# Attention of a two-layer kernel: from a loop over token tiles to one unrolled plan of slots

### What does this kernel compute?

```python
def _L0_attn_ref(x, Wqkv, bqkv, Wo, bo):
    B, S, D = x.shape                       # 8, 512, 128; H = 16, hd = 8
    qkv = (x @ Wqkv.T + bqkv).reshape(B, H, S, 3 * hd)
    q, k, v = jnp.split(qkv, 3, axis=-1)
    scores = jnp.einsum('bhsd,bhtd->bhst', q, k) * (1.0 / math.sqrt(hd))
    vals = jnp.einsum('bhst,bhtd->bhsd', jax.nn.softmax(scores, axis=-1), v)
    return vals.reshape(B, S, D) @ Wo.T + bo

def _L0_ffn_ref(u, centroids, expert_biases, Wr, br, Ws, bs):
    s = jax.nn.softmax(jnp.einsum('bsd,ed->bse', u, centroids) + expert_biases, axis=-1)
    topk_vals, topk_idx = jax.lax.top_k(s, 2)
    g_topk = jnp.sum(jax.nn.one_hot(topk_idx, 16) * topk_vals[..., None], axis=-2)
    routed = jnp.einsum('bse,bseo->bso', g_topk, jnp.einsum('bsd,eod->bseo', u, Wr) + br)
    shared = (jnp.einsum('bsd,eod->bso', u, Ws) + jnp.sum(bs, axis=0)) / 2
    return u + routed + shared

xn = _layernorm(x)
x = x + _L0_attn_ref(xn, ...) * _silu(_L0_ffn_ref(xn, ...))
# ... the second layer: a state-space scan and a top-1 mixture of experts, not touched
```

### Which lines change?

The loop is replaced by one list of slots, unrolled on every engine: slot G does the maximum unit G and the exponential unit G - 26, and weighted values lag 31 slots; a sequence (four tiles) has 64 slots, and everything else has a slot of its own within the 64. The side work is done once per sequence on 128x512 operands instead of once per tile. A score pair has fixed row halves: MX reads rows 0 to 47 of QT and KT, EX rows 64 to 114. Q and K are computed transposed, biased and copied by ScalarE, split into bf16 parts by GpSimd, and laid into three ring buffers by transfers of 8 rows each (24 for the upper half of a pair of tiles, 6 for the lower half of QT, one copy for the lower half of KT), in an order in which the operands of MX and the stationary operand of EX are read with a stride of four elements. The experts are computed transposed, with the weights stationary and in two halves of 64 rows that go to two accumulators; their input is multiplied by the gate on GpSimd before the product, and the gates are written to memory and read back broadcast over the partitions. SiLU is done by a hyperbolic tangent. The first layer's result is transposed back at the end of each sequence.

```diff
+NTOP = 24
+NBOTTOM = 7
...
+RING = 3
+PAIR = 2 * P
+WIN = 64
+UNITS = TILES * NU
+LAGX = 26
+LAGV = 31
+NX = NE0 + 2
+LXP = (1, 5, 9, 13, 17, 18, 21, 25, 29, 33, 34, 37, 41, 45, 49, 50, 53, 57)
...
+        def woven(m, r0, r1, r, c):
+            return m[r0:r1, r, :].rearrange("p (c j x) -> p c j x", c=2, j=NJ)[:, c, :, :]
+
+        def plain(m, r0, r1, r):
+            return m[r0:r1, r, :].rearrange("p (j x) -> p j x", j=NJ)
...
-                    sp.dma_start(QT[HALF * q + SROW:HALF * q + AROW, :, :].rearrange("k h (c s) -> k (h c) s", c=NC),
-                                 nmT[:, :]).then_inc(nm_rows, 16)
-            pipeline(sp, stage)
...
+            def top_rows(pr, side, order):
+                r = pr % RING
+                wait(sp, split_step, 11 * (pr // 2) + (4, 11)[side])
+                for c in range(2):
+                    x0 = PAIR * (pr % 2) + P * c
+                    for n, part in enumerate(order):
+                        sp.dma_start(woven((QT, KT)[side], HD * n, HD * n + HD, r, c),
+                                     parts[:, side, part, x0:x0 + P]).then_inc(top_loaded[r], 16)
+
+            def query_rows(pr):
+                r, x0 = pr % RING, PAIR * (pr % 2)
+                if pr >= RING:
+                    sp.wait_ge(ex_psum, 2 * NU * (pr - 2))
+                top_rows(pr, 0, (0, 0, 1, 0, 1, 2))
+                sp.wait_ge(split_step, 11 * (pr // 2) + 7)
+                for n, part in enumerate((0, 0, 1, 0, 1, 2)):
+                    sp.dma_start(plain(QT, HALF + HD * n, HALF + HD * n + HD, r),
+                                 qparts[:, part, x0:x0 + PAIR]).then_inc(bottom_loaded[r], 16)
+
+            def key_rows(pr):
+                top_rows(pr, 1, (0, 1, 0, 2, 1, 0))
+
+            def key_copy(pr):
+                r = pr % RING
+                sp.wait_ge(top_loaded[r], NTOP * 16 * (pr // RING + 1))
+                sp.dma_start(KT[HALF:NMROW, r, :], KT[0:NROW, r, :]).then_inc(bottom_loaded[r], 16)
+
+            def gates_in(K, i):
+                n = 8 * K + i
+                if n >= 3:
+                    eo = 2 * ((n - 3) % 8) + 1
+                    sp.wait_ge(ff_psum, NX * ((n - 3) // 8) + eo + 2)
+                if i == 0:
+                    sp.wait_ge(gate_stored, 16 * K + 16)
+                sp.dma_start(xg[n % 3][:, :, :],
+                             gate_dram[K % 2, 2 * i:2 * i + 2, :].rearrange("e s -> (e s)").partition_broadcast(P))\
+                    .then_inc(gate_loaded[n % 3], 16)
+
+            for G in SLOTS:
+                k, l = divmod(G, WIN)
+                t = TPB * k + l // NU - 1
+                if l % NU == 4 and 0 <= t < TILES:
+                    sp.wait_ge(ms_emptied, filled("nm", t))
+                    for h in range(NH):
+                        x0 = P * (t % 2) + BLK * h
+                        sp.dma_start(plain(QT, NMROW, AROW, t // 2 % RING)[:, :, x0:x0 + BLK],
+                                     nmT[12 * h:12 * h + 12, :]).then_inc(nm_rows, 16)
+                if 0 <= k + 1 < B:
+                    if l == 30:
+                        query_rows(2 * k + 2)
+                    if l == 40:
+                        key_rows(2 * k + 2)
+                    if l == 46:
+                        key_copy(2 * k + 2)
+                    if l == 49:
+                        sp.wait_ge(ms_emptied, filled("gT", k + 1))
+                        sp.dma_start(gate_dram[(k + 1) % 2], gT[(k + 1) % 2][0:NE0, :]).then_inc(gate_stored, 16)
+                    if l in (50, 52, 56):
+                        gates_in(k + 1, (50, 52, 56).index(l))
+                    if l == 59:
+                        query_rows(2 * k + 3)
+                        key_rows(2 * k + 3)
+                if 0 <= k < B:
+                    if l == 2:
+                        key_copy(2 * k + 1)
+                    if l in (10, 18, 22, 30, 35):
+                        gates_in(k, 3 + (10, 18, 22, 30, 35).index(l))
...
+            def split(K, side, step):
+                n = 11 * K + (0, 7)[side] + step
+                f, (h, m, lo) = qs[side], (parts[:, side, part, :] for part in range(3))
...
+                    pool.tensor_copy(h, f[:, :]).then_inc(split_step, 1)
+                elif step == 1:
+                    pool.wait_ge(split_step, n)
+                    pool.tensor_tensor(f[:, :], f[:, :], h, ALU.subtract).then_inc(split_step, 1)
+                elif step == 2:
+                    pool.wait_ge(split_step, n)
+                    pool.tensor_copy(m, f[:, :]).then_inc(split_step, 1)
+                else:
+                    pool.wait_ge(split_step, n)
+                    pool.tensor_tensor(lo, f[:, :], m, ALU.subtract).then_inc(split_step, 1)
+
+            def unweave(K, part):
+                pool.wait_ge(split_step, 11 * K + 4)
+                pool.tensor_copy(qparts[:, part, :].rearrange("p (t h s) -> p t h s", t=TPB, h=NH),
+                                 parts[:, 0, part, :].rearrange("p (t s h) -> p t h s", t=TPB, h=NH)).then_inc(split_step, 1)
+
...
+            def gated_input(K, e):
+                n = 8 * K + e // 2
+                if e % 2 == 0:
+                    pool.wait_ge(gate_loaded[n % 3], 16 * (n // 3 + 1))
+                x = xg[n % 3][:, e % 2, :]
+                pool.tensor_tensor(x, x, xnT[K % 2][:, :], ALU.mult).then_inc(xg_ready, 1)
...
+                if 0 <= k + 2 < B and l == 56:
+                    normalize(k + 2)
...
+            def head(m, r0, r1, t, h):
+                return woven(m, r0, r1, t // 2 % RING, t % 2).rearrange("p j (s h) -> p (j s) h", h=NH)[:, :, h]
+
+            def max_unit(n):
+                t, u = divmod(n, NU)
+                h, c = divmod(u, NC)
+                if n % (2 * NU) == 0:
+                    loaded(top_loaded, t, NTOP)
+                wait(pe, mx_done, n - 1)
+                pe.matmul(MX[n % 2][:, :], head(QT, 0, NROW, t, h)[:, P * c:P * c + P], head(KT, 0, NROW, t, h),
+                          start=True, stop=True).then_inc(mx_psum, 1)
+
+            def exp_unit(n):
+                t, u = divmod(n, NU)
+                c, h = divmod(u, NH)
+                if n % (2 * NU) == 0:
+                    loaded(bottom_loaded, t, NBOTTOM)
+                if u == 0:
+                    pe.wait_ge(nm_rows, NH * 16 * (t + 1))
+                wait(pe, e_ready, n - 1)
+                x0 = P * (t % 2) + BLK * h
+                pe.matmul(EX[n % 2][:, :], head(KT, HALF, AROW, t, h)[:, P * c:P * c + P],
+                          plain(QT, HALF, AROW, t // 2 % RING)[:, :, x0:x0 + BLK],
+                          start=True, stop=True).then_inc(ex_psum, 1)
+
+            def expert(K, i):
+                if i == 0:
+                    wait(pe, ff_taken, 2 * K)
+                    pe.wait_ge(ms_emptied, filled("xT", K))
+                    w, x = w_sh[:, :], xnT[K % 2][:, :]
+                elif i <= NE0:
+                    pe.wait_ge(xg_ready, NE0 * K + i)
+                    w, x = w_r[:, i - 1, :], xg[(8 * K + (i - 1) // 2) % 3][:, (i - 1) % 2, :]
+                else:
+                    pe.matmul(FA[:, :], b_r64[:, :], gT[K % 2][:, :], start=False, stop=True).then_inc(ff_psum, 1)
+                    return
+                pe.matmul(FA[:, :], w[0:HALF], x[0:HALF], start=(i == 0), stop=False)
+                pe.matmul(FB[:, :], w[HALF:P], x[HALF:P], start=(i == 0), stop=(i == NE0)).then_inc(ff_psum, 1)
+
+            def weighted(a):
+                t, c = divmod(a, NC)
+                pe.wait_ge(e_ready, NH * a + NH)
+                if c == 0:
+                    pe.wait_ge(vp_ready, t + 1)
+                    wait(pe, ot_step, 2 * t - 1)
+                for h in range(NH):
+                    mm = pe.matmul(AV[BLK * h:BLK * h + BLK, :], vp[:, t % TPB, c, h, :], E[:, c % 2, h, :],
+                                   start=(c == 0), stop=(c == NC - 1), skip_group_check=True)
+                mm.then_inc(av_psum, 1)
+
...

...
+                for side, what, at in ((0, "q", 23), (1, "k", 27)):
+                    if nxt and l == at:
+                        pe.wait_ge(ms_emptied, filled(what, k + 1) - 1)
+                        pe.matmul(MS[:, :], w_qk[:, side, :], xnT[(k + 1) % 2][:, :], start=True,
+                                  stop=True).then_inc(ms_filled, 1)
...

...
+            for G in SLOTS:
+                k, l = divmod(G, WIN)
+                now, nxt, was = 0 <= k < B, 0 <= k + 1 < B, 0 <= k - 1 < B
+                if 0 <= G < UNITS:
+                    t, u = divmod(G, NU)
+                    dve.wait_ge(mx_psum, G + 1)
                     if u == 0:
-                        dve.wait_ge(out_step, t0 * OUT + 1)
-                        dve.reciprocal(rden[:, :], OT[:, :, HD]).then_inc(out_step, 1)
-                    elif u == 1:
```

More of the change, by code:

```diff
@@ L134, in build @@
         rden = sb("rden", [P, NJ])
[L135 to L157, removed]
+        vals = sb("vals", [P, TPB, NJ, HD])
```

(201 more changed lines are left out.)

627 lines of the change are left out of this document (169 added, 458 removed).

### Where does the old version spend its time?

One profiled execution on the slowest core, in us unless ns is written; L12 is line 12 of the kernel. 1 busy time (PEld: TensorE's weight loads), 2 busy tenths in 40 slices (PEclk: granted clock), 3 DMA queues, 4 the chain that ended last, 5 costly groups with the idle time before them and its releaser, 6 DMA issues.

```text
span 1128.0 us, 26971 instructions
## 1 busy us (share of the span) xinstructions
PE 928.8 (82%) x8234; PEld 527.3 (47%) x8234; DVE 831.8 (74%) x1823; ACT 730.5 (65%) x1791; POOL 557.5 (49%) x983
## 2 busy tenths in 40 slices
PE   0799999999999999999999998593477646888891
PEld 0344444444444444444444442281355434777681
DVE  5558888888888888888888885449889925444337
ACT  1258888878888788887888886343266543666452
POOL 3346646566465664656646562168336673122132
PEclk9969999999999999999999997567788967999996
DMA  7800000000000000000000000100000287788332
GB/s 211 134 1 2 2 1 1 0 1 0 0 1 0 1 0 0 1 0 1 0 0 1 0 1 1 11 0 0 1 1 0 69 223 186 206 245 235 97 94 74
DMA packets 82889, 51.00 MB, mean 45 GB/s; under 512 B 14601, under 2 KB 78242, under 8 KB 82722
## 3 DMA queue, kind: packets, MB, share of 16 engines
q1 hardware_dynamic: 80802, 46.30, 16.0%
q0 software_dynamic: 2048, 4.21, 1.0%
HBM read 39.26 MB, written 10.85 MB: 44 GB/s over the span
## 4 chain that ended last, share of the span: by engine, by line
PE 45%; DVE 21%; issue 14%; ACT 7%; DMA 6%; POOL 4%; DVEq 2%; SPq 1%; ACTq 0%; POOLq 0%
PE MX L796 9%; PE AV L813 7%; PE FF L832 6%; DMA Tt<-k_scratch 4%; DVE xn L1590 4%; POOL xs_scratch L745 3%; DVE nmax L1598 2%; ACT gsc L1199 2%; ACT E L1237 2%; PE EX L804 2%; PE AV L832 2%; DVE U L1784 2%; PE MA L852 2%; PE MX L1095 2%; PE MB L864 1%
## 5 line engine op out<-in xcount | busy, mean ns | idle before, releaser
L1598 DVE TENSOR_REDUCE nmax<-MX 128x1 f32<-128x512 f32 x512 | 343.0, 677 | 64.2 <-PE MX L796 59.3
L1237 ACT ACTIVATE E<-EX 128x512 f32<-128x512 f32 x512 | 300.6, 612 | 102.3 <-PE EX L804 100.3
L796 PE MATMUL MX<-KT,QT 48*128 48x512 bf16 x512 | 195.9, 393 | 11.6 <-DVE nmax L1598 5.4
L804 PE MATMUL EX<-QT,KT 51*128 51x512 bf16 x512 | 197.6, 396 | 3.3 <-DMA QT<-nmT 2.5
L622 POOL TENSOR_TENSOR gsc<-gsc 128x128 f32<-128x128 f32 (+3 forms) x160 | 172.2, 1076 | 10.0
L813 PE MATMUL AV<-E,vp 128*32 128x256 f32 x2048 | 161.3, 399 | 5.4 <-ACT E L1237 1.4
L832 PE MATMUL FF<-w_r,xnT 128*128 128x256 f32 x384 | 128.6, 431 | 0.0
L1199 ACT ACTIVATE gsc<-FF,g 128x128 f32<-128x128 f32 x384 | 109.4, 372 | 11.8 <-PE FF L832 11.7
L796 PEld LDWEIGHTS MX<-KT,QT 48*128 48x128 bf16 x512 | 47.4, 93 | 131.4 <-issue 74.0
L654 POOL CAST nm<-nmax 128x16 bf16<-128x16 f32 x32 | 6.3, 198 | 204.8 <-DVE nmax L1598 204.8
L994 PE MATMUL MX<-w_cv,hR 128*128 128x256 f32 x192 | 55.2, 430 | 39.3 <-DVE vgb L1780 39.2
(11 more groups left out here) (291 smaller groups left out, 1971.2 us busy)
## 6 DMA issues: line engine op xcount, KB each, us to landing
Tt<-k_scratch SPq DMA_DIRECT2D x16, 1024.0 KB, 8.6
eab<-ea_scratch SPq DMA_DIRECT2D x16, 512.0 KB
x_all<-in_x SPq DMA_DIRECT2D x4, 512.0 KB, 5.7
xs_scratch<-zeros SPq DMA_DIRECT2D x1, 2048.0 KB, 17.8
moe_scratch<-zeros SPq DMA_DIRECT2D x1, 2048.0 KB, 22.1
route_buf<-xs_scratch SPq DMA_DIRECT2D x8, 256.0 KB
U<-moe_scratch SPq DMA_DIRECT2D x8, 256.0 KB, 5.2
out<-fin SPq DMA_DIRECT2D x8, 256.0 KB, 2.3
```

Source lines behind the costliest of these rows:

```text
L796: pe.matmul(MX[u % 2][:, :], QT[HALF * q:HALF * q + SROW, h, P * c:P * c + P], KT[HALF * q:HALF * q + SROW, h, :], start=True, stop=True). ...
L804: pe.matmul(EX[u % 2][:, :], KT[HALF * p:HALF * p + AROW, h, P * c:P * c + P], QT[HALF * p:HALF * p + AROW, h, :], start=True, stop=True). ...
L1237: act.activation(E[:, c % 2, h, :], EX[u % 2][:, :], ACT.Exp, scale=float(HD) ** -0.5).then_inc(e_ready, 1)
L1598: dve.tensor_reduce(nmax[:, u:u + 1], MX[u % 2][:, :], AX.X, ALU.max, negate=True).then_inc(mx_done, 1)
```

### How long did it take before?

| | us |
|---|---|
| median of three runs | 1123.49 (1122.5 to 1124.11) |
| profiled execution | 1129.87, span 1128.0 |
| first score product MX | about 43 |
| first-layer attention and experts end | about 716 |
| busy over the span: PE, DVE, ACT, POOL | 928.8, 831.8, 730.5, 557.5 |

### What did the forecast say?

TensorE was taken to pace the kernel, three engines close behind. Start 57 us, 512 units at 0.93 us (476), stalls 40 and drain 27 gave 600 us; with 407 unchanged, 1007 us, between 940 and 1085 in eight of ten cases.

### Faster or slower?

Change in run time: +13.3%.

The kernel became slower: 1272.74 us (median of four runs, 1262.39 to 1276.76) against 1122.99 us, a ratio of 1.133 (95% interval 1.125 to 1.141).

The account below looks back on a forecast made before the run.

Parts of the forecast that it names:

- those stalls: SyncE's burst of 30 transfers holds up the rows of negated maxima, perhaps 5 us per sequence, 40 us in all.
- TensorE's own work per score unit: Attention loop: weighted values, experts, a score pair and small products give TensorE about 0.86 us a unit, an estimate.
- What bounded the kernel before: Middle stretch of 100 us: TensorE paces, busy 96.4, with VectorE 86.8, ScalarE 81.5, GpSimd 57.7; score pairs already overlap.
- ScalarE and VectorE would be relieved: Scalings, about 6 us of 20 us per tile, leave ScalarE; copies of Q and K leave ScalarE and VectorE.
- a gating product on GpSimd: GpSimd gets 16 gating products per sequence of about 1.27 us each, some 20 us of 64 units.
- 407 us follow the first layer: The rest of the kernel after attention stays as it was, at 407 us.
- The rival named in the prediction: Row transfers and strided score operands are dear: 0.7 us an issue, 1.3 us a unit, 1155 us; slower given 0.09.
- A unit was put at 0.93 us: Attention loop: each of 512 score units takes 0.93 us, 476 us in all, with stalls counted apart.
- a whole score pair was priced at 0.24: TensorE in the loop: a score pair, its halves overlapping, costs 0.24 us, part of 0.86 us a unit.
- The start and the drain: Around the attention loop: about 57 us before the first score and 27 us of drain.

### Why was the prediction wrong?

The forecast was 1007 us and faster; it became 1273 us, 13% slower. The main cause is the order in which SyncE issues its transfers. The change lays Q and K into place with 30 row transfers and one copy per pair of tiles, most of them in bursts that stand ahead of the transfers of the negated maxima, for which the next score product waits. With these same issues only put into other slots the kernel took 1171.15 us instead of 1272.74: 102 of the 150 us, and TensorE's wait for the maxima fell from 102.1 to about 17.5 us. Two terms of the forecast failed most: those stalls, and TensorE's own work per score unit, which keeps even the kernel without most of the stalls far above 1007 us.

Point by point, by terms of the sum:

- **What bounded the kernel before** was read rightly: TensorE paced it, and the score pairs already ran side by side. It was also right that ScalarE and VectorE would be relieved (by 191 and 165 us of busy time), that a gating product on GpSimd takes 1.27 us (measured 1.275) and that 407 us follow the first layer (measured 412).
- **The stalls were foreseen and sized too small**: 5 us per sequence, 40 us in all, against 102. The step that failed priced a row transfer at the 0.43 us that SyncE took for whole-matrix loads; each took 0.65 us. A burst of 30 so lasts 20 us, not 13, and the maxima, nine slots after its start, were ready 10 us before SyncE reached them. The other wait of a sequence, behind 18 row transfers, was overlooked; there the maxima lose some 5 us on SyncE and 5 us more until they have landed, behind the rows and the two 512 KB reads of the gates in flight. The rival named in the prediction had the price, 0.7 us an issue, and expected it to act through the sum of the issues. It acts through their order: the run with all issues kept but spread loses 85 us of the wait. Issuing the maxima from ScalarE instead also takes the waits away, but brought only 27 us (1245.83 us), as ScalarE then stood in the issues for 78 us. The stalls also take TensorE's clock with them, 0.89 granted over the loop against 0.98 before and 0.95 with the issues spread.
- **A unit was put at 0.93 us; with the issues spread it takes 1.23** (628 us for 512), 150 us in all and the largest error of the sum. It explains the missed gain, not the loss: that loop is still 16 us shorter than the 644 us of before. The failed step is TensorE's work, estimated at 0.86 us a unit: in that loop TensorE is busy for 583 us, 1.14 us a unit. Part of it is the maximum's score product, whose moving operand is read with a stride of four elements. It takes 0.62 us instead of 0.39, and one follows another after 0.44 us, while a whole score pair was priced at 0.24. With that operand contiguous (and an earlier start) TensorE is busy for 513 us, 1.00 us a unit. The rest of the gap to 0.86 has no experiment. Waiting is the smaller part of those 628 us: 17.5 us for the maxima, 5 us for gated inputs, and 22 us for VectorE, which has to empty one of the two buffers of the maximum. That happens where TensorE, working in order, has 1.06 us of weighted values and then another side product of up to 1.1 us before the next score product. The loop's row (its length, busy us of TensorE, weight loads, VectorE, ScalarE and GpSimd, granted clock, transfers), and the wait for VectorE in the group of the maximum's product (its 21.5 us are the wait before the first product of all):

```profile
89.00:716.90 627.90, 582.65 (x3783) 196.05 (x3783) 379.92 (x725) 317.83 (x589) 319.20 (x460) 0.95 0.38 94
...
L938 PE MATMUL MX<-KT,QT 48*128 48x512 bf16 x512 | 286.0, 619 | 43.4 <-DVE nmax L1601 21.8 <-DMA KT<-parts 21.5
```

- **The start and the drain.** The first score product was put at 57 us and came at 89.3 (43.4 before), the drain at 27 us took 41 (29 before), together 58 us more than before and 46 us more than forecast. The chain of the start shows why, with a fill of 10.3 us that all loads wait for and 30 row issues in a line, 0.61 us each, before the first product can begin:

```profile
3.43 10.30 DVE KT L1533
...
17.63 7.07 DMA x_all<-in_x
...
84.80 0.61 SPq L474
85.46 0.61 SPq L474
86.77 2.52 DMA KT<-parts
```

With the issues spread, the stride gone and the loads freed from that fill the kernel took 1126.42 us, the same as the 1124.29 of before beside it. The loop then is 41 us shorter than before, and 34 us of later start and 10 us of longer drain give it back. So changing three things, issue order, stride and start, gives the whole loss back, though the start is still 34 us later than before. That better loop takes 603 us, 1.18 us a unit: 1.00 is TensorE's busy time, and 46 us of waits for the maxima are left, as a faster TensorE comes to them sooner.

Two other theories of this study failed. Making the maximum's product fast alone, worth up to 113 us by its spacing, gave 31 us (1241.7 us), as TensorE only reached the late maxima sooner: its wait for them grew from 102.1 to 143.6 us. And the experts' halves of 64 rows do not waste TensorE: joined into products of 128 rows the kernel took 1291.5 us, 19 us more, with TensorE busy for 631 instead of 603 us of the loop.

### What carries over to other kernels?

When work moves from an engine to transfers, lay the issues on the issuing engine's own timeline, at the measured price of one like them, and look for what small, urgent transfer stands behind a burst; here their order cost more than their sum. When a plan replaces a loop, price its start and drain too, since a sequence of four tiles must be ready where one tile was. And a shorter engine time is worth little while the next wait is for something else: take the longest wait away first, and look for it again afterwards, also where the profile names no releaser.

### What did the runs show of the hardware?

- A bf16 moving operand read with a stride of four elements (8 bytes) made a 512-column product take 619 ns, spaced 0.44 us, against 402 ns and 0.24 us contiguous. The strided one takes 0.61 to 0.63 us at full clock (320 to 330 us) and 0.62 us at half (at 338 us). The Trainium skill ("SBUF — State Buffer", "Door 1: The DMA port swizzle") lets bf16 be strided up to 8 elements at no cost; here the measurement differs, and decides.
- SyncE took 0.61 us for a transfer that scatters 128 pieces of 256 bytes over 8 partitions, 0.71 us for the maxima's (12 partitions to 3), and 0.43 us for a plain load of a matrix; ScalarE stood up to 3.1 us for four of the maxima's.
- Products on opposite halves of the rows overlap across statements: a float32 product of 64 rows (start 329.50 us, 0.59 us long) ran beside a bf16 score product of 48 (329.47, 0.63). Joining the halves cost 19 us.
